# Degrees and node scales formed on GpSimd instead of VectorE, with new orders at both ends, in a four-layer graph network

## The edit

`degrees` of VectorE becomes `degree_sums` of GpSimd and `node_scales` moves there too, operation for operation; `degrees` of GpSimd, the power, stays. Two PSUM banks at the end of the last graph are others, with the waits that belong to them. The lists ahead of and after the repeated one are in another order on all five engines. The repeated lists change only by the two pieces:

```diff
--- GpSimd
+            @of_graph
+            def degree_sums(g):
+                own, zero, d = sums[g.three], zero_deg[g.three], deg[g.three]
+                pool.wait_ge(row_sum, g.all(1))
+                pool.wait_ge(col_sum, g.all(1))
+                if g.has(3):
+                    pool.wait_ge(deg_ok, g.before(3).all(1))
+                G.tensor_scalar(zero[:], own[:], 0.0, None, ALU.is_equal).then_inc(deg_in, 1)
+                G.tensor_scalar(d[:, 0, :], own[:, 1, :], 1.0, DEG_EPS, ALU.add, ALU.add).then_inc(deg_in, 1)
+                pool.wait_ge(deg_in, g.th(2, 3))
+                G.tensor_tensor(d[:, 1:3, :], own[:], zero[:], ALU.add).then_inc(deg_in, 1)
+                cols = sum_cols[g.two][:, :, 0:6 * PARTS].rearrange("p t (a i j) -> p a t i j", a=2, i=PARTS)
+                thrice = [P, 2, T, PARTS]
+                if g.has(1):
+                    pool.wait_ge(cols_ok, g.before(1).all(4))
+                if g.has(2):
+                    pool.wait_ge(sums_ps, g.before(2).all(1))
+                G.tensor_copy(cols[:, :, :, 0, :], own[:].unsqueeze(3).broadcast_to(thrice)).then_inc(cols_ok, 1)
+                pool.wait_ge(cols_ok, g.th(1, 4))
+                G.tensor_tensor(sum_left[:], own[:], cols[:, :, :, 0, 0], ALU.subtract).then_inc(cols_ok, 1)
+                pool.wait_ge(cols_ok, g.th(2, 4))
+                G.tensor_copy(cols[:, :, :, 1, :], sum_left[:].unsqueeze(3).broadcast_to(thrice)).then_inc(cols_ok, 1)
+                pool.wait_ge(cols_ok, g.th(3, 4))
+                G.tensor_tensor(cols[:, :, :, 2, :], sum_left[:].unsqueeze(3).broadcast_to(thrice), cols[:, :, :, 1, :],
+                                ALU.subtract).then_inc(cols_ok, 1)
+
+            @of_graph
+            def node_scales(g):
+                sc, dp, zd = scales[g.three], deg_pow[g.three], zero_deg[g.three]
+                pool.wait_ge(deg_out, g.all(1))
...
+                G.tensor_tensor(sc[:, 0, :], zd[:, 0, :], dp[:, 1, :], ALU.subtract)
+                G.tensor_tensor(sc[:, 1, :], dp[:, 2, :], zd[:, 1, :], ALU.subtract)
+                G.tensor_tensor(sc[:, 2, :], dp[:, 0, :], mask_t[:, g.n, :], ALU.mult).then_inc(deg_ok, 1)
...
             for s in range(7, GRAPHS + DEPTH - 1 - 7):
                 add_bias(at(s - 2))
                 values(at(s - 3))
                 rstd_4(at(s - 5))
                 own_blocks(at(s - 4))
+                degree_sums(at(s - 3))
                 degrees(at(s - 3))
                 rstd_0(at(s))
                 add_b1(at(s - 4))
                 rstd_2(at(s - 4))
+                node_scales(at(s - 4))
                 rows_without_edges(0)(at(s - 3))
                 rows_without_edges(1)(at(s - 3))
                 rstd_1(at(s - 3))
                 result(at(s - 6))
--- VectorE
             for s in range(7, GRAPHS + DEPTH - 1 - 7):
                 norm1(at(s - 5))
                 adjacency(at(s - 4))
...
                 residual2(at(s - 6))
-                node_scales(at(s - 5))
                 norm3(at(s - 6))
                 norm0(at(s - 1))
                 part_rest(at(s - 4))
-                degrees(at(s - 4))
                 head(0)(at(s - 4))
                 largest(0)(at(s - 5))
                 part_lo(at(s - 4))
```

More of the change, by code:

```diff
@@ L33 @@
 B_LIN, B_LAP = 5, 4
-B_H2T, B_CONV = (1, 0), (2, 4)
-B_XNT, B_AU = (5, 4), (1, 2)
+B_H2T, B_CONV = (1, 7), (2, 4)
+B_XNT, B_AU = (5, 7), (1, 4)
 B_SETUP, B_ROWS_IN = (4, 5, 2), 3
@@ L434, in _ @@
             load_blocks(at(0))
+            load_laplace()
             scores_out(at(0))
@@ L439, in _ @@
             load_adjacency(at(0))
+            load_features(at(3))
+            load_adjacency(at(1))
             load_blocks(at(1))
-            load_adjacency(at(1))
             scores_out(at(1))
-            load_laplace()
-            load_features(at(3))
             load_weights()
@@ L449, in _ @@
             load_adjacency(at(2))
+            load_features(at(4))
             load_blocks(at(2))
-            load_features(at(4))
             for s in range(7, GRAPHS + DEPTH - 1 - 7):
@@ L459, in _ @@
                 load_adjacency(at(s - 4))
+            store(at(9))
             scores_out(at(13))
             scores_in((0,))(at(13))
+            scores_in((1, 2, 3))(at(13))
+            load_blocks(at(14))
             load_adjacency(at(14))
-            scores_in((1, 2, 3))(at(13))
-            store(at(9))
-            load_blocks(at(14))
             scores_out(at(14))
-            store(at(10))
             scores_in((0,))(at(14))
             scores_in((1, 2, 3))(at(14))
+            load_adjacency(at(15))
             load_blocks(at(15))
-            load_adjacency(at(15))
             scores_out(at(15))
+            store(at(10))
             scores_in((0,))(at(15))
@@ new lines, in node_scales @@
+            @of_graph
+            def node_scales(g):
+                sc, dp, zd = scales[g.three], deg_pow[g.three], zero_deg[g.three]
+                pool.wait_ge(deg_out, g.all(1))
+                if g.n == 0:
+                    pool.wait_ge(s_setup, 3)
+                if g.has(3):
+                    pool.wait_ge(pre_ok, g.before(3).all(1))
+                    pool.wait_ge(r2_ok, g.before(3).all(1))
+                    pool.wait_ge(u3_ok, g.before(3).all(1))
+                G.tensor_tensor(sc[:, 0, :], zd[:, 0, :], dp[:, 1, :], ALU.subtract)
+                G.tensor_tensor(sc[:, 1, :], dp[:, 2, :], zd[:, 1, :], ALU.subtract)
+                G.tensor_tensor(sc[:, 2, :], dp[:, 0, :], mask_t[:, g.n, :], ALU.mult).then_inc(deg_ok, 1)
@@ L620, in _ @@
             values(at(0))
+            rstd_0(at(2))
             rows_without_edges(0)(at(0))
-            rstd_0(at(2))
+            own_blocks(at(0))
             rows_without_edges(1)(at(0))
+            degree_sums(at(0))
             rstd_1(at(0))
+            bias_with_edges()
+            laplace_weights()
+            values(at(1))
             degrees(at(0))
-            bias_with_edges()
-            values(at(1))
             add_bias(at(2))
@@ L630, in _ @@
             add_b1(at(0))
+            node_scales(at(0))
+            degree_sums(at(1))
             degrees(at(1))
-            own_blocks(at(0))
             rstd_2(at(0))
+            node_scales(at(1))
             rows_without_edges(0)(at(1))
@@ L638, in _ @@
             add_b1(at(1))
-            laplace_weights()
-            rstd_0(at(4))
-            own_blocks(at(1))
             values(at(2))
             rstd_4(at(0))
+            rstd_0(at(4))
+            degree_sums(at(2))
             rstd_2(at(1))
-            degrees(at(2))
             rows_without_edges(0)(at(2))
+            own_blocks(at(1))
             rows_without_edges(1)(at(2))
@@ L650, in _ @@
             rstd_0(at(5))
+            degrees(at(2))
+            values(at(3))
+            node_scales(at(2))
+            rstd_4(at(1))
             add_b1(at(2))
-            values(at(3))
-            rstd_4(at(1))
+            degree_sums(at(3))
             own_blocks(at(2))
+            degrees(at(3))
             rstd_0(at(6))
@@ L657, in _ @@
             rows_without_edges(0)(at(3))
+            result(at(0))
             rows_without_edges(1)(at(3))
-            degrees(at(3))
             rstd_1(at(3))
-            result(at(0))
             for s in range(7, GRAPHS + DEPTH - 1 - 7):
@@ L675, in _ @@
             add_b1(at(14))
+            own_blocks(at(14))
             values(at(15))
             rstd_4(at(13))
+            degree_sums(at(15))
             rstd_2(at(14))
             rows_without_edges(0)(at(15))
-            result(at(12))
+            node_scales(at(14))
             rows_without_edges(1)(at(15))
-            own_blocks(at(14))
             rstd_1(final(0))
             rstd_1(final(1))
+            result(at(12))
             degrees(at(15))
-            own_blocks(at(15))
+            node_scales(at(15))
             add_b1(at(15))
             rstd_4(at(14))
+            rstd_2(final(0))
             result(at(13))
-            rstd_2(final(0))
             rstd_2(final(1))
+            own_blocks(at(15))
             rstd_4(final(0))
@@ L939, in _ @@
             projected(at(0))
+            weights(at(0))
             hidden0(at(1))
-            weights(at(0))
-            h0_transposed(at(1))
             part_hi(at(0))
@@ L945, in _ @@
             part_mid(at(0))
+            h0_transposed(at(1))
+            sides(1)(at(0))
             low_weights(at(0))
-            sides(1)(at(0))
+            hidden0(at(2))
             sides(2)(at(0))
@@ L950, in _ @@
             row_sums(at(0))
-            hidden0(at(2))
             column_sums(at(0))
             projected(at(1))
+            row_sums(at(1))
             sums_across(at(0))
@@ L957, in _ @@
             sides(0)(at(1))
-            row_sums(at(1))
             weights(at(1))
             product_ah(at(0))
+            low_weights(at(1))
+            part_hi(at(1))
             h1_transposed(at(0))
```

(212 more changed lines are left out.)

## The computation

```python
def _L2_gnn_ref(H, A, mask, W, b):
    A_hat = A + jnp.eye(N, dtype=A.dtype)
    deg = A_hat.sum(axis=-1)
    dis = (deg + EPS) ** (-0.5)
    A_norm = dis[:, :, None] * A_hat * dis[:, None, :]
    H_lin = jnp.einsum('bni,oi->bno', H, W) + b
    return jax.nn.relu(jnp.einsum('bnm,bmo->bno', A_norm, H_lin) * mask[:, :, None])

def _L3_gnn_ref(x, adj, gamma, beta, W_self, W_neigh):
    ...
    d_out = jnp.sum(adj, axis=1)
    d_in = jnp.sum(adj, axis=2)
    s_out = jnp.where(d_out != 0, jax.lax.rsqrt(d_out), 0.0)
    s_in = jnp.where(d_in != 0, jax.lax.rsqrt(d_in), 0.0)
    A_norm = s_out[:, :, None] * adj * s_in[:, None, :]
    L = eye[None, :, :] - A_norm
    pre = xn @ W_self + jnp.einsum('bij,bjf->bif', L, xn) @ W_neigh
    return jax.nn.softplus(pre)

h = jnp.maximum(_layernorm(x), 0.0); x = x + _L0_gnn_ref(...)   # attention, 4 heads
h = jnp.maximum(_layernorm(x), 0.0); x = x + _L1_gnn_ref(...)   # maximum over 7 relations
h = jnp.maximum(_layernorm(x), 0.0); x = x + _L2_gnn_ref(...)   # normalized convolution
h = jnp.maximum(_layernorm(x), 0.0); x = x + _L3_gnn_ref(...)   # Laplacian and softplus
```

## Where the time went without the edit

| | |
|---|---|
| median of three runs | 693.5 us |
| profiled execution: its own time / its span | 692.51 us / 690.7 us |
| busy: TensorE, VectorE, ScalarE, GpSimd | 624.5, 579.2, 545.7, 364.7 us |
| TensorE busy in 0 to 60 us, 60 to 100 us | 38.13 us, 35.22 us |
| TensorE, VectorE, ScalarE, GpSimd busy in 300 to 500 us | 190.18, 180.11, 171.00, 117.40 us |
| TensorE busy in 500 to 600, 600 to 640, 640 to 691 us | 97.34, 37.62, 35.35 us |
| the no-edge product's wait for the last weight part, 300 to 500 us | 8.7 us, 5 times |

### Its profile

The page is one execution under the profiler, slowest core; times in us unless marked ns, Lnnn a source line. Parts: engine busy times, 40 slices in busy tenths (PEclk is TensorE's granted clock), DMA queues, the critical chain, the costliest instruction groups (busy, mean ns, idle before and its releaser), DMA issues.

```text
span 690.7 us, 19876 instructions
## 1 busy us (share of the span) xinstructions
PE 624.5 (90%) x7191; PEld 497.1 (72%) x7220; DVE 579.2 (84%) x1705; ACT 545.7 (79%) x1271; POOL 364.7 (53%) x435
## 2 busy tenths in 40 slices
PE   4856999989899898989899898989999999989865
PEld 2733868769596877869596777859587877869554
DVE  5786898997979899898989899898989889897731
ACT  3775769978797988979798888979798978976443
POOL 3154583637746556565646646574655655527421
PEclk9978999999999999999999999999999999999996
DMA  8943681460908245180806436180813645200001
GB/s 109 202 135 107 80 141 62 90 110 7 210 3 149 69 107 108 49 168 3 186 33 125 91 97 120 29 187 4 158 59 101 101 106 96 79 2 17 16 1 32
DMA packets 171629, 61.24 MB, mean 89 GB/s; under 512 B 136642, under 2 KB 155147, under 8 KB 171531
## 3 DMA queue, kind: packets, MB, share of 16 engines
q1 hardware_dynamic: 170898, 59.73, 42.0%
q10 hardware_dynamic: 632, 0.22, 0.3%
HBM read 55.60 MB, written 4.33 MB: 87 GB/s over the span
## 4 chain that ended last, share of the span: by engine, by line
PE 49%; DVE 30%; issue 13%; ACT 3%; POOL 2%; DMA 1%; SPq 1%; DVEq 1%; POOLq 0%; ACTq 0%
PE ps L1756 11%; PE ps L1957 7%; PE ps L1742 6%; DVE st L1144 5%; PE ps L1941 4%; DVE adj_tr L1170 3%; PE ps L1855 3%; PE ps L1892 2%; PE ps L1912 2%; DVE best L1350 2%; DVE mv L1148 2%; DVE part L1277 2%; PE ps L1852 2%; PE ps L1805 2%; PE ps L1792 2%
## 5 line engine op out<-in xcount | busy, mean ns | idle before, releaser
L812 ACT ACTIVATE side<-d_all,sd 128x512 bf16<-128x512 f32 x256 | 163.6, 711 | 39.6 <-DVE pos L1288 33.3
L497 POOL TENSOR_TENSOR rstd<-ve,half_neg 128x4 f32<-128x4 f32 (+1 forms) x67 | 83.9, 1252 | 199.8 <-DVE ve L1369 78.9
L1756 PE MATMUL ps<-part,pos 128*128 128x66 bf16 x3072 | 104.0, 194 | 1.0 <-DVE pos L1288 0.7
L1756 PEld LDWEIGHTS ps<-part,pos 128*128 128x128 bf16 x3072 | 100.4, 98 | 4.0 <-DVE pos L1288 1.1
L1288 DVE TENSOR_TENSOR pos<-side,none 128x2048 bf16<-128x2048 bf16 x64 | 85.7, 1339 | 8.7 <-ACT side L812 5.5
L1350 DVE TENSOR_REDUCE best<-ps 128x128 f32<-128x896 f32 x64 | 69.1, 1082 | 14.1 <-PE ps L1856 14.1
L1742 PE MATMUL ps<-part,nmask 128*128 128x66 bf16 x1536 | 54.7, 197 | 20.9 <-DVE part L1277 18.0
L1742 PEld LDWEIGHTS ps<-part,nmask 128*128 128x128 bf16 x1536 | 51.6, 99 | 27.7 <-issue 27.6
L1957 PE MATMUL ps<-u,adj_tr 128*128 128x128 f32 x512 | 61.6, 280 | 0.7 <-ACT u L912 0.7
L1957 PEld LDWEIGHTS ps<-u,adj_tr 128*128 128x128 f32 x512 | 60.1, 197 | 1.4 <-ACT u L912 1.4
L556 POOL TENSOR_TENSOR val<-hv,val 128x512 f32<-128x512 f32 x32 | 42.4, 1344 | 33.4 <-ACT val L778 33.4
(11 more groups left out here) (164 smaller groups left out, 1471.6 us busy)
## 6 DMA issues: line engine op xcount, KB each, us to landing
adj_blk<-in_adj SPq DMA_DIRECT2D x64, 256.0 KB, 7.1
d_all<-d_dram SPq DMA_DIRECT2D x64, 256.0 KB, 5.0
adj_in<-in_adj SPq DMA_DIRECT2D x16, 1024.0 KB, 7.2
x_in<-in_x SPq DMA_DIRECT2D x16, 256.0 KB, 2.9
out_y<-y_out SPq DMA_DIRECT2D x15, 256.0 KB, 6.1
d_dram<-sd_t SPq DMA_DIRECT2D x64, 2.0 KB, 1.4
w_sb<-in_L_gnn_W SPq DMA_DIRECT2D x7, 64.0 KB, 2.3
b_sb<-in_L_gnn_b SPq DMA_DIRECT2D x1, 256.0 KB, 3.5
```

The source lines that it names most:

```text
L497: G.tensor_tensor(rstd[:, cut], ve[:, cut], half_neg[:, cut], ALU.pow).then_inc(power, 1)
L812: last = A.activation(side[:, t, :], d_all[:, h, :], ACT.Sign, bias=sd[:, 0, h, t:t + 1])
L1756: last = mm(ps[:, B_HEADS[q] + i // 2, o:o + VAL], pos[h % 2][:, t, i * P:(i + 1) * P], parts[n][:, t, h, :], start=False, stop=(i % 2 == ...
```

## Forecast, written ahead of the run

The prediction took VectorE's stretch up to the last weight part, then TensorE, as the bound, with TensorE becoming the bound after the change: 693.5 - 15.5 (wait) - 5 (ends) = 673 us, range 665 to 685.

## Measured

Faster: a run takes 1.1% less time than it did.

The change takes the kernel from 693.19 us (median of four runs) to 685.46 us: a ratio of 0.9887, with a 95% interval of 0.9863 to 0.9911. That is 7.7 us faster, where 20 us were forecast, and outside the forecast range; it is a change of 1.1%, clear of noise but under the 2% from which the forecast calls a kernel faster. The profiled execution has a span of 684.0 us, against 690.7 us before.

What follows compares the result with a forecast made beforehand.

Steps and rivals of the forecast that it cites:

- GpSimd has room: On GpSimd, ten added small operations cost at most 5.3 us a graph, fitting waits for VectorE of 4.7 and 3.4 us.
- TensorE was held by VectorE's stretch: Before the no-edge product TensorE waits 18.0 us over the run for VectorE, whose stretch sheds 2.6 us a graph.
- the wait caps the gain: TensorE's mid-run wait of 1.74 us a graph limits the gain; 15.5 of 18.0 us over the run counted as gained.
- The rival, stalls between VectorE and GpSimd: GpSimd's extra work slows two-input VectorE operations by 3.2 us, wait grows 0.6 us a graph, about 702 us; slower 0.05.
- The ends: First 60 and last 51 us, where TensorE idles 22 and 16 us: 5 us gained from lighter VectorE and new orders.
- The prediction's price of 0.53 us an operation: On GpSimd, each added small operation costs up to 0.53 us, the price of its smallest two-input operation.

## Afterwards

### Why the prediction was wrong

**The main cause.** The gain of the repeated pattern was lost to one new wait. The degree sums and their power were put on GpSimd ahead of x1b, the sum that VectorE's second residual needs, so VectorE waited 2.34 us for x1b in a graph (22.0 us in ten waits) and the pattern, the time from one graph to the next, stayed at 39.31 us (39.25 before). That the new length is so near the old one is a coincidence as far as the runs show, for another chain of waits sets it. With that one sum moved to where GpSimd was idle, and nothing else, the pattern fell to 37.71 us and the kernel took 670.8 us instead of 685.5; some 2 us of that lie behind the last graph's start, where TensorE's clock differs, as told below.

**The step that failed: "GpSimd has room".** The prediction counted 3.7 us of new work against the 4.7 us a graph for which GpSimd waits for VectorE before the third layer norm's power. The size was not the error: the degree sums took 2.95 us in a middle graph (412.86 to 415.81). The wait is real too, but it comes after x1b in GpSimd's list, and x1b had 1.44 us to spare, not 4.7. GpSimd's way from the fourth norm's power to the end of x1b grew by 3.06 us, alone more than that, and VectorE, without the degrees, came for x1b 0.63 us earlier on the same count. 1.44 less 3.06 and 0.63 leaves 2.25 us missing, and the wait measures 2.34 us. Idle time of an engine that works through its list in order is room only for pieces whose successors up to that idle time can also be late.

**What was right: TensorE was held by VectorE's stretch, and the wait caps the gain.** The forecast took TensorE's wait of 1.74 us a graph as the cap, since the pieces take 2.6 us off VectorE. With the bias sum out of the way the pattern fell by 1.54 us, from 39.25 to 37.71, close to it. The time of that run, 670.8 us, is near the 673 us forecast, but it is the time of another kernel than the one forecast. With the node scales alone on GpSimd, 1.1 us off VectorE, the pattern fell by 0.9 to 1.0 us. So VectorE's stretch was on the path, and the second piece could add only about 0.6 us to what the first gave (38.28 against 37.71 us).

**The rival, stalls between VectorE and GpSimd, was real but small.** The prediction's way to a slower kernel was that GpSimd's new work slows VectorE's operations; it was put at 3.2 us a graph with an outcome of 702 us. In the change itself VectorE's last weight part keeps its 1.24 us. With x1b placed just ahead of the degree sums it ran beside that part, which then took 1.73 us, and the pattern was 38.17 instead of 37.71 us: about half a microsecond. GpSimd pays more than VectorE: the power of the degrees went from 2.30 us on the mean to 2.93, and a sum of 128x8 that can take 0.20 us took 0.89 on the mean. In the middle graph above, 1.1 of the 2.95 us of degree sums are the stretch of that one sum. The rest of the way to x1b grew by only 0.1 us on balance: the own blocks and the power took 2.0 us more, the first norm's power and its two followers 1.9 us less.

**The ends were forecast at 5 us and gave about 7.** By the start of the edge mask in each graph, the 0.6 us lost between graph 4 and 13 apart, the first four graphs gain 6.9 us and the last two 3.4 us, and the stretch behind the start of graph 15 gives back 3.0 us. With the new orders alone, both pieces back on VectorE, the kernel took 690.9 us, so the orders are worth 2.7 us. Of the stretch behind graph 15, 2.1 us are lost ahead of the last half graph's convolution, and 2.3 us in it, on a lower clock: its linear product takes 1.51 us instead of 0.98 and its adjacency product 3.80 instead of 2.06, by the chains of the two kernels (before the change, then after it; start us, us, what):

```profile
660.46 0.98 PE ps L1892 x8
...
662.66 2.06 PE ps L1912 x16
```

```profile
652.86 1.51 PE ps L1894 x8
...
655.58 3.80 PE ps L1914 x16
```

The remaining 1.4 us come back behind the convolution. There the kernel before is the one on the lower clock: its last Laplace linear product takes 3.75 us, against 2.66 us after the change (TensorE's timeline, before and then after):

```profile
674.66 3.75 PE L1941 MATMUL ps<-w_both,zt 128*128 128x256 f32 x8 [0.75 <-ACT zt L902]
```

```profile
669.06 2.66 PE L1944 MATMUL ps<-w_both,zt 128*128 128x256 f32 x8 [0.75 <-ACT zt L954]
```

### What to carry to other kernels

Before work is moved to an engine with idle time, look behind the place of insertion in that engine's list: each output formed between there and the next idle time will be late, and the smallest spare time among those outputs is the room, not the idle time. Count the shift of the consumer too, for the engine that gets lighter can come for those outputs sooner (here by 0.63 us). When a gain is missing in a repeated pattern, compare the pattern's length and look for a new wait in it; moving one independent piece ahead of the inserted work can bring the gain back, as it did here: 1.6 us a graph, 14 us between graphs 4 and 13.

### What the runs showed of the hardware

Small GpSimd operations have no fixed price beside a busy VectorE. The sum that forms the degrees, 128x8, took 1.30 us in a middle graph of the changed kernel and 0.20 us in the run with x1b formed ahead of the degree sums; zero_deg took 0.24 and 1.25 us in the same two. Each of the two long ones ended 0.1 us behind VectorE's last weight part, an operation on two tensors that ran beside it (its ends are 414.74 and 408.20 us). Over all graphs the sum took 890 and 203 ns on the mean (changed kernel, then x1b ahead of the degree sums):

```profile
L550 POOL TENSOR_TENSOR deg<-sums,zero_deg 128x8 f32<-128x8 f32 x16 | 14.2, 890 | 1.3
```

```profile
L550 POOL TENSOR_TENSOR deg<-sums,zero_deg 128x8 f32<-128x8 f32 x16 | 3.3, 203 | 1.3
```

The prediction's price of 0.53 us an operation was a mean over such cases: by GpSimd's timeline of the kernel before, operations of that group (L500) took 0.20 us at 403.79 us and 1.25 us at 416.44 us.

The granted clock fell near the end of both kernels, but in different work. These rows of busy time by stretch (times from to, length, then busy us and instructions of TensorE, weight loads, VectorE, ScalarE and GpSimd, the granted clock, DMA share and GB/s) hold the last half graph's convolution, before and then after:

```profile
660.00:670.00 10.00, 8.68 (x73) 8.29 (x73) 4.27 (x21) 3.20 (x11) 1.27 (x3) 1.00 0.01 2
```

```profile
650.00:660.00 10.00, 6.87 (x34) 6.12 (x33) 0.00 (x0) 4.62 (x15) 1.86 (x6) 0.66 0.01 1
```

A clock of 1.00 is 2.4 GHz, and 0.66 is a mean over a stretch that was partly at 1.2 GHz. In the last Laplace linear product it was the other way, 0.50 before and 0.71 after:

```profile
674.66:678.41 3.75, 3.75 (x8) 2.49 (x8) 0.69 (x1) 2.52 (x6) 1.25 (x1) 0.50 0.01 2
```

```profile
669.06:671.72 2.66, 2.65 (x8) 1.69 (x8) 0.69 (x1) 2.41 (x6) 0.17 (x1) 0.71 0.01 3
```

Ahead of both stretches of the convolution TensorE ran matmuls with gaps of 1 to 2 us, in which it waited for ScalarE. The run with x1b formed ahead of the degree sums has 0.66 there too (640 to 650 us), while the run with x1b in GpSimd's idle time has 1.00 (635 to 645 us); these two end 5.6 us apart, where their patterns explain about 4. Each of these is one execution of its kernel. What decides where the clock falls stays open.
